# Graph attention over 8,192 entities: second part of the entities in the adjacency's queue, guards placed anew, one bank of denominators, DMA adds in two segments

## The chip, the cores and the metric

One Trainium2 chip, 8 cores. Each core holds 1,024 of the 8,192 items (rows) and all 8,192 entities; nothing is exchanged between cores. The time is the device time of the slowest core, in microseconds.

## The reference

```python
def ref(item_embs, entity_embs, adj, W, a):        # x, entities: 8192 x 64
    scores = (item_embs @ W @ a1)[:, None] + (entity_embs @ W @ a2)[None, :]
    e = jnp.where(scores > 0, scores, 0.2 * scores)
    e = jnp.where(adj > 0, e, NEG_BIG)             # adj 8192 x 8192, int32
    attention = softmax(e, axis=1)
    h = attention @ entity_embs + item_embs
    return elu(h)
out = layernorm(x + ref(x, ...), axis=-1)
```

## The kernel before, in words

**Tiles and stages.** A core treats 65 tiles of 127 entities (one of the 128 partitions is kept for a guard row) by 1,024 items. `SEGMENTS` groups them in five stages (the code calls them segments): tiles 0-1, 2-11, 12-23, 24-40 and 41-64. T24 is tile 24. Scores are bounded by a guard for each item and stage, which is the largest of that stage's edge codes; it replaces the maximum of the softmax, and the stages are joined at the end by scales.

**One tile's way.** GpSimd's queue loads the adjacency in 19 pieces, cast from int32 to bf16 (L383). DVE turns a tile's entries to codes (`find_code`, L768), folds pairs of tiles into a running maximum (`find_largest`, L784), and both halves at the end of a stage (`fold_largest`, L792). PE turns the maximum (L549), DVE reduces it (L804) and makes the guard in four small steps, PE spreads it (L557), ACT keeps it as a row (L435). For each tile PE then adds code and guard into a bank of scores (L577, and L583 on a stage's first tiles, until a DMA has put the row into the codes). A tile "by ACT" has a relu before this (L412) and an exponential behind it (L419); a tile "by DVE" has one DVE step (`make_expo`, L826) and an exponential (L422). `ON_ACT` sets the share of tiles by ACT in each stage. Two tiles later PE weighs the entities by the probabilities (`weigh`, L597), and for each pair of tiles adds up the denominators (`add_up`, L613).

**The order.** Each engine has its own fixed order of work. `USES` is the list of the users of the three rotating score banks, and PE and ACT walk through it: the tiles, the turn of the maxima of stage s+1 behind tile `FIRST[s+1]-LEADS[s]`, the spreading of the guard, the turned sums of the stage before. DVE walks through the tiles as well; between them it takes the steps towards the next guard (codes, maxima, fold) in equal parts from `steps_to_guard`.

**The entities.** They lie in SBUF in two parts (`T_TILES`): tiles 0-23 and 24-64. t is the entities' part of the score (`find_t`, L712 to L719: products, sums, least value), from which `find_w` makes the codes' weights. The second part is loaded by SP's queue once piece 2 of the adjacency (tiles 5-9) has landed (`ENT_AFTER_PIECE`), its t is found among the steps to the third guard, ahead of tile 20's code (`T_AT`), its least value is spread by PE ahead of the turn for stage 2, and `find_w` follows behind the third guard.

**The denominators.** One PSUM bank, `acc_den`, is summed per stage, copied out by ACT (L449), turned by PE (`turn_den`, L630), kept (L455) and joined by DVE in stage 4 (`join_dens`, L887 to L891). In stage 4, seven of the twelve pairs are not added up by PE; GpSimd's queue copies or adds their probabilities into three sums by DMA (L390, L394), and PE adds these up at the end (`add_up_sums`, L623).

Of the kernel before, what the change touches and what calls it, by code (L numbers as in the profile page):

```python
# [13 lines left out]
P = 128  # L14
# [45 lines left out]
def build_program(n_rows, n_entities, n_features):  # L60
# [60 lines left out]
    with ExitStack() as ctx:  # L121
# [53 lines left out]
        den_parts = sb_t("den_parts", [P, S - 1, CB * 4])  # L175
        den_seg = sb_t("den_seg", [P, S, RB])
# [26 lines left out]
        def spare(q):  # L203
# [4 lines left out]
                  for at in range(SUM_BASE, SUM_BASE + 2 * ACCUMULATORS, 2)]  # L208
# [47 lines left out]
        den_added = [sem(f"den_added{q}") for q in range(ACCUMULATORS)]  # L256
# [768 lines left out]
```

## Time and profile before

| | us |
|---|---|
| median of 3 runs (lowest, highest) | 201.56 (200.77, 202.32) |
| the profiled execution's own time | 200.64 |
| its span, slowest core (core 1) | 199.1 |
| spans of the eight cores | 196.7 to 199.1 |
| busy: PE, ACT, DVE, POOL | 151.5, 136.0, 129.9, 32.8 |

A page shows one execution on its slowest core. PE is TensorE's matmuls, DVE VectorE, ACT ScalarE, POOL GpSimd, SP SyncE. "Idle before" is the time an engine stood still ahead of an instruction, with the one that released it behind the arrow. In a timeline, neighbours of one kind are merged; matmuls are pipelined, so the step from one start to the next is shorter than the duration shown, and an x4 counts two weight loads and two matmuls.

### The profile page before, as it was taken

Reading aid. Unit: us, or ns where it says so; the run is one execution under the profiler, and the core shown is the slowest. Engines: PE = TensorE matmul, PEld = TensorE weight load, DVE = VectorE, ACT = ScalarE, POOL = GpSimd, SP = SyncE. Lnnn points to the kernel's source line nnn. Section 1 sums busy time; section 2 is a strip of 40 time slices with the busy share of each in tenths; the row PEclk is TensorE's granted clock in tenths of the full one; section 3 lists DMA queues with packets and bytes.
Section 4 is the critical chain, followed back from the end, with each engine's and each line's share of the span. In section 5 each row is a group of like instructions: output and inputs, shape, how many; then the busy total and the mean of one; then the engine's idle time right before and its main releaser. Section 6 shows DMA issues by size and latency. Waiting matters only on the chain.

```text
span 199.1 us, 2870 instructions; the slowest of 8 cores (196.7 to 199.1 us)
## 1 busy us (share of the span) xinstructions
PE 151.5 (76%) x785; PEld 39.2 (20%) x785; DVE 129.9 (65%) x255; ACT 136.0 (68%) x144; POOL 32.8 (16%) x51
## 2 busy tenths in 40 slices
PE   1405340289997699969999999899999989999700
PEld 0104100211312122312213212221133212222200
DVE  3296679648997897978948695731224494760494
ACT  2003124278897988767999998779899999994210
POOL 7940000000000000000000000000587733600000
PEclk9999999999999999999999999999999999999975
DMA  4999999999999999999999500000579994990001
GB/s 61 200 168 174 163 173 229 222 175 174 184 165 180 173 164 179 178 177 166 186 169 175 106 0 0 0 2 11 211 194 188 195 199 87 193 208 5 3 0 54
DMA packets 5738, 27.34 MB, mean 137 GB/s; under 512 B 892, under 2 KB 986, under 8 KB 4442
## 3 DMA queue, kind: packets, MB, share of 16 engines
q0 software_dynamic: 4752, 24.38, 68.2%
q1 hardware_dynamic: 826, 2.77, 5.6%
q8 instruction: 7, 0.11, 0.2%
q14 instruction: 9, 0.07, 0.2%
q10 hardware_dynamic: 144, 0.00, 0.0%
HBM read 36.49 MB, written 0.26 MB: 185 GB/s over the span
## 4 chain that ended last, share of the span: by engine, by line
PE 45%; DMA 21%; DVE 18%; issue 10%; ACT 2%; POOL 2%; DVEq 1%; another core or an unknown queue 0%; ACTq 0%; POOLq 0%
DMA mask<-adj 21%; PE acc L597 20%; PE z L577 11%; PE acc_den L613 8%; DVE largest L784 4%; DVE mask L768 3%; POOL mask L383 2%; DVE t_raw L716 2%; DVE largest L712 2%; PE z L583 1%; ACT probs L419 1%; DVE largest L792 1%; PE z L549 1%; PE z L630 1%; PE acc_den L623 1%
## 5 line engine op out<-in xcount | busy, mean ns | idle before, releaser
L412 ACT ACTIVATE z<-s_row,t 128x1024 f32<-128x1024 f32 x48 | 53.5, 1114 | 9.1 <-DVE t_max L804 6.0
L597 PE MATMUL acc<-probs,ent_sb 128*64 128x512 f32 x204 | 54.7, 624 | 0.2 <-ACT probs L422 0.2
L419 ACT ACTIVATE probs<-z,t 128x1024 f32<-128x1024 f32 x39 | 42.9, 1108 | 10.0 <-PE z L577 5.8
L577 PE MATMUL z<-mask,score_weights 128*128 128x512 bf16 x130 | 39.4, 396 | 4.4 <-ACT beta_row L435 3.8
L768 DVE TENSOR_SCALAR mask<-mask,w_col 128x1024 bf16<-128x1024 bf16 x65 | 28.9, 481 | 10.1 <-DMA mask<-adj 9.6
L784 DVE TENSOR_TENSOR largest<-largest,mask 128x2048 bf16<-128x2048 bf16 (+1 forms) x24 | 28.7, 1197 | 0.7 <-DVE mask L768 0.5
L613 PE MATMUL acc_den<-probs,ones 128*1 128x512 f32 x188 | 25.8, 591 | 0.0
L826 DVE SCALAR_TENSOR_TENSOR probs<-s_row,t_neg,z 128x1024 f32<-128x1024 f32 x12 | 15.3, 1278 | 15.0 <-PE z L577 15.0
L390 POOL DMA_DIRECT2D mask<-mask x3 | 1.7, 556 | 129.2 <-ACT mask L419 127.8
L422 ACT ACTIVATE probs<-probs,t_col 128x1024 f32<-128x1024 f32 x12 | 13.7, 1145 | 6.5 <-DVE probs L826 6.5
L577 PEld LDWEIGHTS z<-mask,score_weights 128*128 128x128 bf16 x130 | 8.7, 98 | 42.2 <-issue 40.0
L597 PEld LDWEIGHTS acc<-probs,ent_sb 128*64 128x64 f32 x204 | 10.7, 136 | 22.2 <-issue 22.2
L549 PE MATMUL z<-ident_bf,largest 128*128 128x128 bf16 x40 | 3.8, 254 | 14.3 <-DVE largest L792 14.3
L597 PE MATMUL acc<-mask,ent_sb 128*64 128x512 f32 x56 | 14.4, 612 | 0.1
L826 DVE SCALAR_TENSOR_TENSOR mask<-s_row,t_neg,z 128x1024 f32<-128x1024 f32 x5 | 6.4, 1279 | 11.1 <-PE z L583 8.3
L379 POOL TENSOR_TENSOR largest<-largest,ent_sb 128x320 f32<-128x320 f32 x11 | 12.8, 1163 | 0.0
L464 ACT ACTIVATE s_row<-z 128x1024 f32<-128x1024 f32 x1 | 1.0, 1025 | 14.8 <-PE z L533 14.8
L383 POOL DMA_DIRECT2D mask<-adj x19 | 10.2, 630 | 0.3 <-issue 0.3
L419 ACT ACTIVATE mask<-z,t 128x1024 f32<-128x1024 f32 x9 | 9.9, 1101 | 0.3 <-PE z L583 0.3
L804 DVE TENSOR_REDUCE t_max<-z 128x8 f32<-128x1024 f32 x5 | 6.1, 1225 | 5.1 <-PE z L549 5.1
L394 POOL DMA_DIRECT2D mask<-mask x7 | 6.6, 949 | 8.9 <-ACT mask L422 6.3
L583 PE MATMUL z<-beta_row,ones_bf 1*128 1x512 bf16 x36 | 7.6, 421 | 0.0
(116 smaller groups left out, 118.1 us busy)
## 6 DMA issues: line engine op xcount, KB each, us to landing
mask<-adj POOLq DMA_DIRECT2D x8, 1280.0 KB, 76.2
mask<-mask POOLq DMA_DIRECT2D x10, 512.0 KB, 4.9
mask<-adj POOLq DMA_DIRECT2D x4, 768.0 KB, 35.7
mask<-probs POOLq DMA_DIRECT2D x4, 512.0 KB, 7.4
mask<-adj POOLq DMA_DIRECT2D x3, 512.0 KB, 25.5
ent_sb<-ent SPq DMA_DIRECT2D x1, 1312.0 KB, 15.3
mask<-adj POOLq DMA_DIRECT2D x1, 1024.0 KB, 76.4
ent_sb<-ent SPq DMA_DIRECT2D x1, 768.0 KB, 7.6
```

The source lines that it names most:

```text
L379: nc.gpsimd.tensor_tensor(ent_parts, before, ent_sb[:, k:k + CHUNK, :], ALU.add).then_inc(ent_added, 1)
L383: pool.dma_start(mask[:, at:end, :], adj[c, :, i:i + end - at, :]).then_inc(adj_in[q], 16)
L412: nc.scalar.activation(scores(u % Z_SLOTS), s8_row[:], ACT.Relu, bias=t_8[:, k:k + 1]).then_inc(relu_made, 1)
L419: ins = nc.scalar.activation(probs_of(k), scores(slot), ACT.Exp, bias=t_2[:, k:k + 1])
L422: ins = nc.scalar.activation(probs_of(k), probs_of(k), ACT.Exp, bias=t_col[:, k:k + 1])
L577: mm = pe.matmul(z[:, slot, half], score_weights[:], mask[:, k, half_cols(half)], start=not BY_ACT[k], stop=True, skip_group_check=True)
L583: mm = pe.matmul(z[:, slot, half], ones_bf[at:at + 1, :], beta_row[at:at + 1, s % 2, :], start=False, stop=True, skip_group_check=True)
L597: mm = pe.matmul(acc[half * F:(half + 1) * F, :], ent_sb[:, k, :], probs_of(k)[:, half_cols(half)], start=(k == FIRST[s]), stop=(k == FIRS ...
L613: mm = pe.matmul(acc_den[at:at + 1, :], ones[:, 0:1], probs_of(q)[:, half_cols(half)], start=(PAIR[q] == FIRST_ADDED_UP[s]), stop=True, sk ...
L768: nc.vector.tensor_scalar(mask[:, k, :], mask[:, k, :], 0.0, w_col[:, k:k + 1], ALU.is_gt, ALU.mult).then_inc(code_made, 1)
L784: nc.vector.tensor_tensor(to, before, mask[:, first:last + 1], ALU.max).then_inc(largest_made, 1)
L826: nc.vector.scalar_tensor_tensor(out=probs_of(k), in0=s8_row[:], scalar=t_neg8[:, k:k + 1], in1=scores(Z_OF[k]), op0=ALU.max, op1=ALU.add) ...
```

## The change

Five things at once:

- **Entities.** The second part (tiles 24-64) is loaded by GpSimd's queue, issued right behind piece 7 of the adjacency (tiles 20-22) and ahead of piece 8 (tile 23). SP no longer loads it.
- **Its t** is found by DVE behind the third guard (tiles 12-23), a block a tile; the least value has a use of its own (`MIN`) of a score bank behind tile 9, and the codes of stage 3 begin behind it. `find_w` is split: weights first, shifts and biases later. For the first part, the items' part of the score is found behind the first fold.
- **Leads and shares.** `LEADS` goes from [1, 3, 6, 5] to [1, 7, 6, 6]: the turn for stage 2 stands behind T5 and not T9, that for stage 4 behind T35 and not T36. `ON_ACT[0]` makes tile 1 one by ACT.
- **Denominators.** All five stages add into rows of one bank through `pick` (one column of ones of five for each stage), so one copy, one turn and one join at the end stand for five.
- **DMA adds.** Pairs 4, 5 and 6 of stage 3 (T32 to T37) go into two sums by DMA as well, with one pair more of room for probabilities; at the end there are five sums and not three. Slots are taken by the least recently used.

```diff
-ON_ACT = [0.34, 1, 0.67, 0.75, 0.6]
-LEADS = [1, 3, 6, 5]
+ON_ACT = [0.6, 1, 0.67, 0.75, 0.6]
+LEADS = [1, 7, 6, 6]
-T_AT = [0, 20]
+MIN_AT = [0, -3]
-ENT_AFTER_PIECE = [0, 2]
+ENT_AFTER_PIECE = [0, 7]
-ADDED_PAIRS = [0, 1, 2, 3, 4, 7, 8]
-ACCUMULATORS = 3
-LATE_PAIRS = 4
+ADDED_PAIRS = [[], [], [], [4, 5, 6], [0, 1, 2, 3, 4, 7, 8]]
+ACCUMULATORS = [0, 0, 0, 2, 3]
+LATE_PAIRS = [0, 0, 0, 1, 4]
...
+        MIN_USES = {FIRST[FIRST.index(T_TILES[q]) - 1] + MIN_AT[q]: q for q in range(1, PARTS)}
...
-            for part in range(1, PARTS):
-                sp.wait_ge(adj_in[ENT_AFTER_PIECE[part]], 16)
-                load_ent(part)
...
                 pool.dma_start(mask[:, at:end, :], adj[c, :, i:i + end - at, :]).then_inc(adj_in[q], 16)
+                for part in range(1, PARTS):
+                    if q == ENT_AFTER_PIECE[part]:
+                        tiles = slice(T_PARTS[part], T_PARTS[part + 1])
+                        pool.dma_start(ent_sb[:, tiles], ent[:, tiles]).then_inc(ent_in[part], 16)
...
+            for k in ADDED:
+                if SEG[k] < S - 1:
+                    add_probs(k)
             pool.wait_ge(beta_made, S)
...
-                if evicts:
-                    evict_den(SEG[q] - 1)
...
+                for c in range(CB):
+                    mm = pe.matmul(z[:, slot, 0, c * P:(c + 1) * P], part_min[:, part:part + 1].broadcast_to([P, P]), ident[:],
+                                   start=(c == 0), stop=(c == CB - 1), is_transpose=True)
...
-                        mm = pe.matmul(acc_den[at:at + 1, :], ones[:, 0:1], probs_of(q)[:, half_cols(half)],
-                                       start=(PAIR[q] == FIRST_ADDED_UP[s]), stop=True, skip_group_check=True)
+                        mm = pe.matmul(acc_den[at:at + S, :], pick[:, s, :], probs_of(q)[:, half_cols(half)],
+                                       start=(PAIR[q] == 0), stop=True, skip_group_check=True)
...
-            def join_dens():
+            def count_no_edge():
+
+                nc.vector.tensor_scalar(den_seg[:, S], no_edge[:], float(M), None, ALU.mult)
...
                 if not BY_ACT[k]:
                     make_expo(k)
+                if k - 1 in MIN_USES:
...
+                    keep_min(part, USES.index((MIN, part)) % Z_SLOTS)
+                    find_w(part)
+                    shift_s(part)
+                    find_biases(part)
```

## Rows read from the trace of the kernel before

**Rows 1.** The page's busy tenths in 40 slices of 4.98 us each.

```profile
PE   1405340289997699969999999899999989999700
...
ACT  2003124278897988767999998779899999994210
...
GB/s 61 200 168 174 163 173 229 222 175 174 184 165 180 173 164 179 178 177 166 186 169 175 106 0 0 0 2 11 211 194 188 195 199 87 193 208 5 3 0 54
```

**Rows 2.** The page's chain that ended last, shares of the span.

```profile
PE 45%; DMA 21%; DVE 18%; issue 10%; ACT 2%; POOL 2%; DVEq 1%; another core or an unknown queue 0%; ACTq 0%; POOLq 0%
```

**Rows 3.** Stage 3: busy us (instructions) of PE, PEld, DVE, ACT, POOL; clock; DMA share; GB/s.

```profile
98.00:135.00 37.00, 36.05 (x200) 8.46 (x196) 25.27 (x42) 33.74 (x36) 0.00 (x0) 1.00 0.40 69
```

**Rows 4.** The page's DMA issues: KB each, us to landing.

```profile
mask<-adj POOLq DMA_DIRECT2D x8, 1280.0 KB, 76.2
...
ent_sb<-ent SPq DMA_DIRECT2D x1, 1312.0 KB, 15.3
```

**Rows 5.** Timeline of DVE, 26 to 87 us (start, us, line, [idle before]).

```profile
26.36 0.88 DVE L768 TENSOR_SCALAR mask<-mask,w_col 128x1024 bf16<-128x1024 bf16 x2 [2.56 <-DMA mask<-adj]
...
29.08 1.27 DVE L826 SCALAR_TENSOR_TENSOR probs<-s_row,t_neg,z 128x1024 f32<-128x1024 f32 x1
...
46.86 0.49 DVE L768 TENSOR_SCALAR mask<-mask,w_col 128x1024 bf16<-128x1024 bf16 x1 [0.76 <-DMA mask<-adj]
...
48.79 1.22 DVE L712 TENSOR_TENSOR largest<-ent_sb,wa 128x1024 f32<-128x1024 f32 x1
...
55.81 0.20 DVE L719 TENSOR_REDUCE part_min<-t_raw 128x1 f32<-128x41 f32 x1
...
67.04 2.07 DVE L768 TENSOR_SCALAR mask<-mask,w_col 128x1024 bf16<-128x1024 bf16 x5
...
78.28 0.88 DVE L768 TENSOR_SCALAR mask<-mask,w_col 128x1024 bf16<-128x1024 bf16 x2 [1.06 <-DMA mask<-adj]
...
86.05 0.69 DVE L792 TENSOR_TENSOR largest<-largest 128x1024 bf16<-128x1024 bf16 x1
```

**Rows 6.** The group of the maxima by line and shape (busy, mean ns).

```profile
L784 DVE TENSOR_TENSOR largest<-largest,mask 128x2048 bf16<-128x2048 bf16 x23 | 28.0, 1219 | 0.7 <-DVE mask L768 0.5
```

**Rows 7.** Timeline of PE, 36 to 87 us.

```profile
36.16 1.01 PE L549 MATMUL z<-ident_bf,largest 128*128 128x128 bf16 x8 [8.82 <-DVE largest L792]
...
41.17 1.01 PE L577 MATMUL z<-mask,score_weights 128*128 128x512 bf16 x2 [0.94 <-ACT beta_row L435]
...
42.65 1.98 PE L597 MATMUL acc<-probs,ent_sb 128*64 128x512 f32 x4
...
51.15 1.04 PE L613 MATMUL acc_den<-probs,ones 128*1 128x512 f32 x8
...
62.63 0.61 PE L549 MATMUL z<-ident_bf,largest 128*128 128x128 bf16 x8 [1.14 <-DVE largest L792]
...
69.25 0.59 PE L577 MATMUL z<-mask,score_weights 128*128 128x512 bf16 x2 [1.83 <-ACT beta_row L435]
...
86.89 0.61 PE L549 MATMUL z<-ident_bf,largest 128*128 128x128 bf16 x8 [1.88 <-DVE largest L792]
```

**Rows 8.** Timeline of PE, 98 to 127 us.

```profile
108.79 0.66 PE L630 MATMUL z<-ident,den_sb 128*128 128x128 f32 x4
...
126.46 0.61 PE L549 MATMUL z<-ident_bf,largest 128*128 128x128 bf16 x8 [0.95 <-DVE largest L792]
```

**Rows 9.** Timeline of DVE, 121 to 158 us.

```profile
121.31 1.28 DVE L826 SCALAR_TENSOR_TENSOR probs<-s_row,t_neg,z 128x1024 f32<-128x1024 f32 x1 [1.94 <-PE z L577]
...
156.91 1.51 DVE L887 TENSOR_TENSOR den_seg<-den_parts 128x32 f32<-128x32 f32 x1 [2.19 <-ACT scale L490]
```

**Rows 10.** Timeline of PE in stage 4.

```profile
161.16 0.59 PE L577 MATMUL z<-mask,score_weights 128*128 128x512 bf16 x2 [0.44 <-ACT probs L419]
```

**Rows 11.** Timeline of all engines, the tail.

```profile
181.97 1.46 PE L623 MATMUL acc_den<-mask,ones 128*1 128x512 f32 x10
...
186.42 0.17 DVE L940 TENSOR_REDUCE den_seg<-z 128x8 f32<-128x16 f32 x1 [8.17 <-PE z L630]
```

More of the change, by code:

```diff
@@ L255, in build_program @@
         probs_used = sem("probs_used")
-        den_added = [sem(f"den_added{q}") for q in range(ACCUMULATORS)]
+        den_added = [sem(f"den_added{q}") for q in range(ADDING_SUMS)]
+        summed = sem("summed")
         den_evicted = sem("den_evicted")
@@ L325, in wait_slot_free @@
                     engine.wait_ge(ent_kept, 1)
+                elif kind == MIN:
+                    engine.wait_ge(min_kept, q + 1)
                 elif BY_ACT[q]:
@@ L336, in wait_probs_free @@
                 for q in [q for q in ADDED if PAIR[q] == before]:
-                    n = ADDED.index(q)
-                    engine.wait_ge(den_added[n % ACCUMULATORS], 16 * (n // ACCUMULATORS + 1))
+                    engine.wait_ge(den_added[SUM_OF[q]], 16 * (TURN[q] + 1))
+                last_summed = [q for q in SUMMED if PAIR[q] == before][-1:]
+                for q in last_summed:
+                    engine.wait_ge(summed, SUMS_MADE[q])
         @block.sync
@@ L541, in sum_entities, with spread_s @@
                           ).then_inc(ent_summed, 1)
+            def spread_s():
+                pe.wait_ge(s_made, 1)
+                for b in range(RB):
+                    mm = pe.matmul(scores(0)[:, b * P:(b + 1) * P], s8_col[:, b:b + 1].broadcast_to([P, P]), ident[:],
+                                   start=(b % CB == 0), stop=(b % CB == CB - 1), is_transpose=True)
+                mm.then_inc(s8_spread, 1)
             def turn_largest(s, slot):
-                if s + 1 < S and T_PART_OF[s + 1] > T_PART_OF[s]:
-                    spread_min(T_PART_OF[s + 1], slot)
-                    pe.wait_ge(min_kept, T_PART_OF[s + 1] + 1)
                 pe.wait_ge(largest_folded, s + 1)
@@ L607, in add_up @@
                 pair = [k] if SLOT[k] % 2 == 0 else [k - 1, k]
-                if pair[0] == FIRST[s] and s > 0:
-                    pe.wait_ge(den_evicted, s)
                 for q in pair:
@@ L654, in _ @@
                         weigh(q - LAG)
-                        if ENDS_PAIR[q - LAG] and q - LAG not in ADDED:
+                        if ENDS_PAIR[q - LAG] and q - LAG not in ADDED + SUMMED:
                             add_up(q - LAG)
@@ L676, in _ @@
                     elif kind == SUMS:
-                        if q + 1 < S:
-                            turn_den(q, slot)
                         turn_acc(q, slot)
@@ L681, in _ @@
                         sum_entities(slot)
+                    elif kind == MIN:
+                        spread_min(q, slot)
         @block.vector
@@ L753, in _ @@
+            for n in range(len(T_BLOCKS[0]) + 1):
+                find_t(0, n)
             dve.wait_ge(x_in, 16)
@@ L933, in _ @@
                     step(*where)
+            for k in range(KT - SUM_LAG, KT):
+                if k in SUMMED:
+                    sum_probs(k)
             for step, where in joins:
```

263 lines of the change are left out of this document (156 added, 107 removed).

## The prediction

> **What bounds the kernel now.** I read the slices first [rows 1]. The queue moves some 175 GB/s until 113 us and then almost nothing; PE and ACT are thin until 40 us and near full from there to 183 us. So there are two stretches: up to 40 us the first two guards wait for the adjacency, and from 40 us PE sets the pace, with ACT close beside it (in stage 3 PE is busy 36.1 and ACT 33.7 of 37.0 us) [rows 3]. The chain of waits says the same: PE 45%, DMA 21%, DVE 18% [rows 2]. Next I looked on PE's timeline for stalls behind 40 us. There are few: 1.14 us ahead of the turn for stage 2, 1.83 ahead of T12, 1.88 ahead of the turn for stage 3 [rows 7], 0.95 ahead of that for stage 4 [rows 8]. Each is a wait for a guard, and so for DVE and the adjacency behind it. The change moves these guards, so the question is where PE stands when each is ready.
>
> **Head: 1.2 us gained.** DVE finds the first codes and the first guard about 1 us sooner, but then stands 2.56 us before T5's code, for piece 2 to land at 26.36 [rows 5]: nothing is gained. If that cover were gone it would be worth that 1 us. Behind it `make_expo` of T1 goes from DVE to ACT. It lies on the way to the second guard: 29.08 to the next step, 1.2 us [rows 5]. ACT is idle there [rows 1]. The turn at 36.16 and T2's scores at 41.17 [rows 7] come 1.2 us sooner; T2 starts at 40.0.
>
> **The turn for stage 2, behind T5: a new stall.** PE's work up to T5 ends at 52.12 in the old kernel (the denominators' step at 51.15 lasts 0.97 to the next start) [rows 7]; now at 50.9. When is this guard's maximum ready? It needs all codes up to T23. A tile is 1280 KB / 5 = 0.262 MB in SBUF [rows 4], at 175 GB/s 1.5 us [rows 1]. Piece 2 (up to T9) lands at 26.36 and T18 and T19 at 46.86 [rows 5]: 20.5 us for ten tiles that need 15.0, so the 1312 KB of entities [rows 4] cost the queue 5.5 us. Now they stand behind T22: T22 lands at 26.4 + 13 x 1.5 = 45.9, the entities at 51.4, T23 at 52.9. Then DVE has its code (0.49), a maximum (1.22) and the fold (0.69), with the small gaps between them 2.6 us [rows 5, 6]. PE turns at 55.6: it stands 4.7 us where it stood 1.1.
> The entities' load is issued by POOL, which is free behind its 19 issues; only pieces 8 and later are behind it, and only T23 is wanted soon.
> The Trainium skill (DMA: Bandwidth & Descriptors, "Issuing engines are not separate DMA queues") says that transfers started by different engines run on the same 16 DMA engines and interleave. The trace agrees: the load from SP's queue took 15.3 us to land, beside the pieces [rows 4]. By that rule the move saves no bytes, it only chooses who waits.
>
> **PE at the slower pace behind it: 2.0 us.** After 8.82 us idle, the eight turns took 1.01 us, after 1.14 us idle 0.61; two score matmuls 1.01 at 41.17 and 0.59 at 69.25; two weighings 1.98 at 42.65 [rows 7] where the usual one is about 1.08. That is the level of 1.2 GHz against 2.4, though the column of the granted clock stays at 1.00. The old kernel's start at 41.17 lost 2.0 us by it (0.4 on the scores, 0.9 on the weighing, and at the same ratio an estimated 0.7 on its guard rows and the next scores). Bounds for a stall of 4.7 us: 0 (as after 1.83 us) and 2.0 (as after 8.82). I take 2.0.
> The Trainium skill (TensorE: Matmul & The Clock Gate, "Why this matters for your kernels") says that PE-idle gaps between bursts drop the array to its half rate; by it the 2.0 holds, without it my sum is 1.3 us less (below).
>
> **From there to T12.** The old kernel needs 52.12 to 61.49 for T6 to T9, and 62.63 to 67.42 for turn, T10, T11 and the spreading [rows 7]: 14.2 us. One `turn_den` goes (0.5) [rows 8]; three transposes more in `MIN` come (0.3, from the same row). T12 starts at 55.6 + 14.0 + 2.0 = 71.6, old 69.25: 2.3 late. The 1.83 us ahead of T12 are gone, the guard being long ready.
>
> **The turn for stage 3: 1.6 us late.** `find_t` takes 48.79 to 55.99, 7.2 us [rows 5]; it moves from ahead of the third guard to behind it. From the turn at 62.63 to stage 3's first code at 67.04 it took 4.4 us [rows 5, 7], 1.5 of it the nine small steps of `find_w`, so a guard is made 2.9 us after its turn, at 58.5, and t is there at 65.7; but `MIN` stands behind T9 on PE, 55.6 + 9.4 + 2.0 = 67.0. With spreading, least value and the weights, shifts and biases (2.7 us, an estimate: 1.5 for nine small steps, more waits among them now, 0.9 for the four transposes and the least value) the codes of stage 3 begin at 69.7, old 67.04. From there to the end of the fold it was 19.7 us, 1.06 of it a wait for a landing at 78.28 [rows 5], which is hidden now. The turn comes at 86.9 + 2.7 - 1.1 = 88.5, old 86.89. PE, at 86.8, stands 1.7. So T24 is 1.6 to 2.0 late; I take 1.8.
>
> **Stage 3: 2.6 us gained.** `turn_den` goes: 0.5. Six tiles are no longer added up: 3 x 0.97 = 2.9 of PE [rows 7]. But ACT is busy 33.7 of 37.0 us here [rows 3] and gets back only one copy of a bank and one small step. The turn for stage 4 hangs on `make_expo` of T35, at 121.31 [rows 9]: now 121.31 + 1.8 - 0.5 = 122.6, then 1.28, a maximum and the fold: turned at 125.9, old 126.46 [rows 8]. But T36 now lies behind the turn (0.54 + 1.01): +1.0; two pairs' denominators behind it are gone: -1.9. T41 starts 0.9 early by PE, 0.8 by ACT's row of relu and exponential (1.1 each). From +1.8 to -0.8. The six DMAs are issued by POOL between 120 and 135 us, when the adjacency has landed [rows 1] and before T41's; in the bound they cost 0, or up to one landing if a slot is waited for.
>
> **Stage 4 and the tail: nothing.** `turn_den` -0.5. `join_dens` (1.51 us and three small ones, behind a wait of 2.19 for ACT) [rows 9] leaves DVE; it delays the next `make_expo`, and PE stands 0.44 us for the exponential behind it at 161.16 [rows 10], with 0.17 shortly before: -0.6. At the end five sums stand for three: six matmuls of 0.25 from 181.97 on become ten [rows 11], +0.9; PE is the last engine there, nothing hides them. DVE's tail has one small step more, 0.3 from start to start [rows 11]. Other changes (five columns for one in the denominators' weights, a one-time `pick`, the guard's split steps) I cost at 0: weight loads of one and of 64 columns both lie beside matmuls, and DVE is 65% busy. Uncovered they would be 0.05 us a pair, 1 us in all.
>
> **The sum.** T41 -0.8, stage 4 -0.5 -0.6, tail +0.9 +0.3: -0.7 us. Against the profiled execution's 200.64 that is 199.9. The median of the runs lies 0.9 higher, 201.56, which gives 200.9. What a measurement of this kernel can tell from no change is about 1%, 2 us.
>
> **The rivals.**
> (A) As summed, 200.9: 40%.
> (B) Faster: T23 does not wait for all of the entities, and its maximum is ready before PE is at 50.9. For: the packets of neighbours in a queue may overlap. Against: landings here follow the bytes. Then no stall and no slow pace: T12 at 65.5, codes of stage 3 at 64.5. Next late is the adjacency: T40 lands near 80, fold at 82.3, T24 4.4 us early; the last tiles land near 115 as now [rows 1], so stage 4's turn is ready at 119.5 at best. In all -6: 195.2. 15%.
> (C) PE keeps its pace through the stall. `MIN` then waits for t (65.7, not 67.0), so 1.3 us come back: 199.6. 15%.
> (D) Slower: the entities' 1.34 MB go through GpSimd's queue at the pace of its cast tiles, 175 GB/s, 7.7 us and not 5.5. The queue's rate for plain copies isn't in the trace before 139 us. T23 then lands at 55.1, and all three guards behind it move by 2.2: 203.1. It decides from a landing of about 54. 18%.
> (E) The change doesn't do what it says in stage 3: ACT is the bound there, or a DMA add holds a slot, and the 2.6 becomes 1: 202.5. 12%.
>
> **How the numbers follow.** Faster by over 1% (under 199.5): B, half of C (8), the lower edge of A (9): 32%. Slower by over 1% (over 203.6): two fifths of D, an edge of E and of A: 22%. Within: 46%. The range reaches to near B below and past D above, 196.0 to 204.0; outside lie most of B and the far end of D, with some 20%.
>
> **What would show it.** The head: turn for stage 1 at 35.0. The stall: PE idle 4 to 5 us ahead of the turn near 55.6, released by DVE's fold, T23's code near 52.9; the matmuls behind it at about 1.0. T12 near 71.6, T24 near 100.2, T41 near 134.6. ACT nearly without idle from T32 on. If T23's code runs before 50 us, B is right and my queue is wrong; if after 54, D.

## The result, and the profile after

The changed kernel takes **202.5 us** (median of 20 runs, 201.59 to 204.63), the kernel before 201.87 in 20 runs beside it (200.74 to 203.13). The ratio is **1.0042, 95% interval 1.0023 to 1.0060**: slower by 0.4%, a difference smaller than the 1% that I had called measurable, but resolved here. A second set of 12 runs gave 1.0049 (1.0028 to 1.0070). The forecast was 200.9 against 201.56, a ratio of 0.997. The profiled execution has a span of 200.7 us and a time of its own of 202.28, where before had 199.1 and 200.64: +1.6. That is more than the runs show (0.6 us between these medians, 1.2 in the second set), since the profiled execution of the kernel before, at 200.64, was faster than any of its 20 runs.

The page of the kernel after. Its slices, of 5.02 us each, with the granted clock, answer [rows 1]:

```profile
PE   1323360399379899979999998799999999999700
...
ACT  2000751366329999876999998899799999992210
PEclk9999999999969999999999999999999999999975
...
PE 38%; DMA 23%; issue 14%; DVE 11%; ACT 9%; POOL 3%; DVEq 1%; ACTq 0%; POOLq 0%
...
ent_sb<-ent POOLq DMA_DIRECT2D x1, 1312.0 KB, 45.5
```

There is a new hole in PE at 50 to 55 us (3 tenths), with a granted clock of 0.6 in the slice behind it. ACT has 3 and 2 tenths at 50 to 60 us. In the chain, PE has fallen from 45% to 38% and ACT risen from 2% to 9% [rows 2]. The second part of the entities now lands 45.5 us after its issue, the pieces ahead of it included.

DVE of the slowest core (start, us, line, idle before), against [rows 5]:

```profile
26.43 0.88 DVE L818 TENSOR_SCALAR mask<-mask,w_col 128x1024 bf16<-128x1024 bf16 x2 [3.12 <-DMA mask<-adj]
...
46.02 0.49 DVE L818 TENSOR_SCALAR mask<-mask,w_col 128x1024 bf16<-128x1024 bf16 x1 [2.16 <-DMA mask<-adj]
...
53.45 0.49 DVE L818 TENSOR_SCALAR mask<-mask,w_col 128x1024 bf16<-128x1024 bf16 x1 [3.89 <-DMA mask<-adj]
...
55.44 0.69 DVE L842 TENSOR_TENSOR largest<-largest 128x1024 bf16<-128x1024 bf16 x1
...
70.38 0.87 DVE L818 TENSOR_SCALAR mask<-mask,w_col 128x1024 bf16<-128x1024 bf16 x2
```

The head's cover holds: piece 2 lands at 26.43, 26.36 before. T23's code waits 3.89 us for its landing behind the entities and runs at 53.45. Stage 3's codes begin at 70.38.

PE of the same core, against [rows 7, 8]:

```profile
35.03 1.01 PE L581 MATMUL z<-ident_bf,largest 128*128 128x128 bf16 x8 [6.39 <-DVE largest L842]
...
40.11 1.01 PE L609 MATMUL z<-mask,score_weights 128*128 128x512 bf16 x2 [0.94 <-ACT beta_row L472]
...
56.28 1.01 PE L581 MATMUL z<-ident_bf,largest 128*128 128x128 bf16 x8 [4.10 <-DVE largest L842]
57.08 1.06 PE L609 MATMUL z<-mask,score_weights 128*128 128x512 bf16 x2
...
67.46 0.65 PE L558 MATMUL z<-ident,part_min 128*128 128x128 f32 x4
...
70.16 0.59 PE L609 MATMUL z<-mask,score_weights 128*128 128x512 bf16 x2 [0.62 <-ACT z L449]
...
72.67 0.60 PE L609 MATMUL z<-mask,score_weights 128*128 128x512 bf16 x2
...
89.22 0.61 PE L581 MATMUL z<-ident_bf,largest 128*128 128x128 bf16 x8 [1.24 <-DVE largest L842]
...
100.65 0.60 PE L609 MATMUL z<-mask,score_weights 128*128 128x512 bf16 x2
...
126.66 0.61 PE L581 MATMUL z<-ident_bf,largest 128*128 128x128 bf16 x8 [1.74 <-DVE largest L842]
...
135.54 0.59 PE L609 MATMUL z<-mask,score_weights 128*128 128x512 bf16 x2
```

The four turns are the L581 rows, at 35.03, 56.28, 89.22 and 126.66; T2, T12, T24 and T41 start at 40.11, 72.67, 100.65 and 135.54. In the kernel before, T24 started at 98.31 and T41 at 135.36. So 2.34 us are lost by T24, all but 0.2 of them come back by T41, and the rest of the loss arises behind it. The tail, all engines, against [rows 11]:

```profile
182.47 2.32 PE L656 MATMUL acc_den<-mask,pick 128*5 128x512 f32 x18
...
187.60 1.08 PE L629 MATMUL acc<-probs,ent_sb 128*64 128x512 f32 x4
...
191.10 1.63 DVE L1035 SCALAR_TENSOR_TENSOR probs<-z,scale,mask 128x64 f32<-128x64 f32 x8 [0.17 <-DVE mask L1031]
```

An x4 of L629 is the weighing of one tile, which the profile records as four matmuls; its weight loads have rows of their own, on PEld. The last weighing begins at 187.60, 186.24 before: +1.36. The final sums on DVE begin 1.79 us later than before (191.10 against 189.31).

### The profile page after: what moved, and what is told of

Read it like the earlier page. It is cut to its first block, busy times and chain, and to the rows that moved or that the text cites. A ratio compares the mean times of both kernels' runs of the same rounds, so it can differ in the third digit from the quotient of the medians.

```text
span 200.7 us, 2785 instructions; the slowest of 8 cores (198.2 to 200.7 us)
## 1 busy us (share of the span) xinstructions
PE 151.3 (75%) x759; PEld 39.2 (20%) x759; DVE 128.5 (64%) x254; ACT 134.6 (67%) x137; POOL 38.0 (19%) x58
## 3 DMA queue, kind: packets, MB, share of 16 engines
q1 hardware_dynamic: 682, 1.42, 3.5%
## 4 chain that ended last, share of the span: by engine, by line
PE 38%; DMA 23%; issue 14%; DVE 11%; ACT 9%; POOL 3%; DVEq 1%; ACTq 0%; POOLq 0%
DMA mask<-adj 23%; PE acc L629 16%; PE z L609 8%; PE acc_den L643 8%; ACT probs L456 4%; DVE mask L818 3%; POOL mask L408 2%; DVE largest L834 2%; ACT z L449 2%; PE acc_den L656 1%; PE z L615 1%; PE z L581 1%; DVE largest L842 1%; ACT mask L456 1%; DVE probs L1035 1%
## 5 line engine op out<-in xcount | busy, mean ns | idle before, releaser
L449 ACT ACTIVATE z<-s_row,t 128x1024 f32<-128x1024 f32 x49 | 54.5, 1115 | 16.3 <-DVE t_max L854 13.3
L629 PE MATMUL acc<-probs,ent_sb 128*64 128x512 f32 x188 | 51.5, 638 | 0.2 <-ACT probs L459 0.2
L456 ACT ACTIVATE probs<-z,t 128x1024 f32<-128x1024 f32 x37 | 40.7, 1104 | 8.1 <-PE z L615 5.3
L418 POOL DMA_DIRECT2D mask<-probs x2 | 1.2, 601 | 109.1 <-ACT probs L456 108.8
L643 PE MATMUL acc_den<-probs,pick 128*5 128x512 f32 x156 | 21.7, 593 | 0.0
L878 DVE SCALAR_TENSOR_TENSOR probs<-s_row,t_neg,z 128x1024 f32<-128x1024 f32 x10 | 12.8, 1277 | 12.6 <-PE z L609 11.8
L629 PE MATMUL acc<-mask,ent_sb 128*64 128x512 f32 x72 | 18.8, 612 | 0.4 <-ACT mask L459 0.2
L878 DVE SCALAR_TENSOR_TENSOR mask<-s_row,t_neg,z 128x1024 f32<-128x1024 f32 x6 | 7.7, 1280 | 14.7 <-PE z L615 8.6
L581 PE MATMUL z<-ident_bf,largest 128*128 128x128 bf16 x40 | 4.2, 271 | 16.8 <-DVE largest L842 16.8
L456 ACT ACTIVATE mask<-z,t 128x1024 f32<-128x1024 f32 x12 | 13.1, 1102 | 2.1 <-PE z L615 1.3
L629 PEld LDWEIGHTS acc<-probs,ent_sb 128*64 128x64 f32 x188 | 10.2, 139 | 21.3 <-issue 21.3
L404 POOL TENSOR_TENSOR largest<-largest,ent_sb 128x320 f32<-128x320 f32 x11 | 12.8, 1163 | 0.0
L459 ACT ACTIVATE probs<-probs,t_col 128x1024 f32<-128x1024 f32 x10 | 11.4, 1142 | 1.4 <-DVE probs L878 1.4
L615 PE MATMUL z<-beta_row,ones_bf 1*128 1x512 bf16 x36 | 7.9, 433 | 0.0
## 6 DMA issues: line engine op xcount, KB each, us to landing
ent_sb<-ent POOLq DMA_DIRECT2D x1, 1312.0 KB, 45.5
```

What stands on the lines that cost most here:

```text
L404: nc.gpsimd.tensor_tensor(ent_parts, before, ent_sb[:, k:k + CHUNK, :], ALU.add).then_inc(ent_added, 1)
L449: nc.scalar.activation(scores(u % Z_SLOTS), s8_row[:], ACT.Relu, bias=t_8[:, k:k + 1]).then_inc(relu_made, 1)
L456: ins = nc.scalar.activation(probs_of(k), scores(slot), ACT.Exp, bias=t_2[:, k:k + 1])
L459: ins = nc.scalar.activation(probs_of(k), probs_of(k), ACT.Exp, bias=t_col[:, k:k + 1])
L615: mm = pe.matmul(z[:, slot, half], ones_bf[at:at + 1, :], beta_row[at:at + 1, s % 2, :], start=False, stop=True, skip_group_check=True)
L629: mm = pe.matmul(acc[half * F:(half + 1) * F, :], ent_sb[:, k, :], probs_of(k)[:, half_cols(half)], start=(k == FIRST[s]), stop=(k == FIRS ...
```

## The experiments

From one profile to the next the adjacency lands 1 to 2 us earlier or later. So I read **differences between milestones**, found on each core and then the median over the eight cores of one profile. In this table T12, T24 and T41 stand for the first guard-row matmul of the tile (L583, in the changed kernel L615), which comes 0.54 us behind the start of its scores. "Stage 3" is T24 to T41; "stage 4" is T41 to the last weighing; the times are us from the span's start. The ratios are to the kernel before, with 95% intervals. The experiments ran in four sets on three chips, each set beside the kernel before.

| kernel | ratio | idle ahead of turn for stage 2 | T12 | T24 | stage 3 | stage 4 |
|---|---|---|---|---|---|---|
| before | 1 | 1.1 | 69.0 | 97.1 | 37.1 | 50.3 |
| after | 1.0042 (1.0023 to 1.0060) | 3.8 | 71.9 | 99.9 | 34.9 | 51.5 |
| c_after_again | 1.0049 (1.0028 to 1.0070) | 5.3 | 73.2 | 101.2 | 34.9 | 51.5 |
| e1 | 0.9998 (0.9964 to 1.0032) | 1.5 | 69.5 | 99.8 | 34.9 | 51.5 |
| e2 | 1.0095 (1.0064 to 1.0127) | 4.9 | 73.1 | 101.2 | 36.1 | 50.4 |
| e3 | 1.0036 (1.0010 to 1.0061) | 1.5 | 73.0 | 100.9 | 34.9 | 51.5 |
| e4 | 1.0037 (1.0011 to 1.0062) | 5.8 | 73.8 | 101.8 | 34.9 | 50.4 |
| e5 | 1.0322 (1.0269 to 1.0374) | 4.9 | 73.3 | 101.4 | 38.2 | 51.2 |
| e6 | 1.0132 (1.0094 to 1.0170) | 5.6 | 73.5 | 102.6 | 35.2 | 51.5 |
| e7 | 1.0013 (0.9985 to 1.0041) | 1.7 | 69.6 | 98.8 | 36.6 | 50.3 |
| e8 | 1.0000 (0.9967 to 1.0033) | 1.1 | 70.0 | 99.4 | 34.8 | 51.7 |
| e9 | **0.9935 (0.9906 to 0.9964)** | 1.3 | 69.9 | 99.8 | 34.8 | 50.0 |
| e10 | 0.9998 (0.9968 to 1.0027) | 1.9 | 69.3 | 99.8 | 34.9 | 50.4 |
| e11 | 0.9996 (0.9965 to 1.0027) | 2.0 | 69.6 | 98.6 | 37.1 | 50.4 |
| e12 | 0.9988 (0.9952 to 1.0024) | 1.1 | 69.9 | 99.4 | 36.6 | 49.1 |
| e13 | 1.0028 (0.9994 to 1.0062) | 1.1 | 70.1 | 99.1 | 37.1 | 51.2 |
| e14 | 1.0058 (1.0017 to 1.0100) | 1.1 | 69.7 | 99.6 | 37.8 | 50.0 |

In some rows the cores do not agree, and the median hides it. In e8 and e9 stage 3 is 34.8 us on five cores and 36.3 to 36.4 on three, in e13 stage 4 is 51.2 on five and 50.6 on three, and in e5 stage 4 is 51.2 on five and 52.3 to 52.8 on three. In e14 stage 3 is 37.5 to 39.0. For e8 and e9 the cause stands at the end of this document.

A second thing has to be known to read the ratios. The time of an execution is longer than the span of its slowest core, by 1.5 to 1.6 us on average for nearly every kernel here, the kernel before among them. For e4 and e10 it is 1.9, and for e2 2.4; these three stay within 0.15 us of that in all their runs. For e5, e7 and e12 it wavers around 1.9 to 2.2. No profile shows what happens outside the spans, so the cause is open, but a ratio of these kernels holds up to 0.9 us that is none of their stages'.

**c_after_again: the changed kernel, unedited**, so that the experiments have a twin.

> The changed kernel itself, beside the next three on one chip. Both theories: a ratio of 1.002 to 1.006 as before.

203.91 us against 202.67. The stall is 5.3 us in this profile and 3.8 in the first, yet stages 3 and 4 last the same to 0.1 us. That is how well the differences repeat.

**e1: the entities behind T23**, on the changed kernel.

```
-ENT_AFTER_PIECE = [0, 7]
+ENT_AFTER_PIECE = [0, 8]
```

> The changed kernel with the entities' second part issued behind piece 8 (T23) and not ahead of it. Theory 1 (the guard for stage 2 waits for T23, and T23 for the entities): T23's code runs near 48 and not 53.5 us, the stall ahead of the turn for stage 2 falls from 4.1 us to under 1 us, PE does not fall to the slower pace, T24 starts 4 to 5 us sooner, near 96; stage 4's turn then hangs on the last landings (115) and on T35, and the whole is 3 to 5 us faster than the changed kernel, a ratio to the kernel before of 0.98 to 0.99. Rival (the way over t, MIN and the weights sets stage 3's guard anyway, now that the entities land later by one tile): the stall goes but T24 stays near 100, and the ratio stays at 1.004.

The median is 202.85, the ratio 0.9998: half a per cent better than the twin, and no faster than before. The stall shrank to 1.5 us and T12 came at 69.5, but T24 stayed near 99.8. What took its place is seen on core 1, the slowest; DVE first:

```profile
71.91 0.49 DVE L818 TENSOR_SCALAR mask<-mask,w_col 128x1024 bf16<-128x1024 bf16 x1 [1.51 <-DMA mask<-adj]
...
80.19 0.88 DVE L818 TENSOR_SCALAR mask<-mask,w_col 128x1024 bf16<-128x1024 bf16 x2 [1.61 <-DMA mask<-adj]
```

and PE:

```profile
88.80 0.61 PE L581 MATMUL z<-ident_bf,largest 128*128 128x128 bf16 x8 [3.21 <-DVE largest L842]
...
89.83 1.98 PE L629 MATMUL acc<-probs,ent_sb 128*64 128x512 f32 x4
```

The codes of stage 3 begin sooner and then wait 1.51 and 1.61 us for landings; PE reaches the next turn early and stands there 3.21 us. Behind it PE runs at the slower pace: 1.98 us for a tile's weighing that usually takes 1.08. So the gain is lost in two steps. Against the changed kernel's first profile T12 is 2.4 us sooner, but the turn for stage 3 only 1.0 (86.9 against 88.0): the entities' bytes are in the queue in either place, and the landings take back 1.4. From that turn to T24 it then takes 13.5 us in the median, 12.0 on every core of the changed kernel: 1.5 us more, by the pace. The Trainium skill (DMA: Bandwidth & Descriptors, "Issuing engines are not separate DMA queues") says that transfers interleave on the same 16 DMA engines whichever engine started them; the landings agree, with 53.45 for T23 behind the entities and waits of 1.5 and 1.6 us later on when they stand behind T23.

**e2: the changed kernel without added pairs in stage 3.**

```
-ADDED_PAIRS = [[], [], [], [4, 5, 6], [0, 1, 2, 3, 4, 7, 8]]
-ACCUMULATORS = [0, 0, 0, 2, 3]
-LATE_PAIRS = [0, 0, 0, 1, 4]
+ADDED_PAIRS = [[], [], [], [], [0, 1, 2, 3, 4, 7, 8]]
+ACCUMULATORS = [0, 0, 0, 0, 3]
+LATE_PAIRS = [0, 0, 0, 0, 4]
```

> The changed kernel without the DMA adds of stage 3: PE adds up T32 to T37 itself, three sums at the end again. Theory 1 (the adds save PE 2.9 us of which ACT lets through some 1.7, and the two more sums cost 0.9 at the end): stage 3 takes 1 to 2 us more from T24 to T41, the tail 0.9 less, and the whole is 0 to 1 us slower than the changed kernel, ratio 1.004 to 1.009. Rival (ACT is the bound in stages 3 and 4, and what PE saves only turns into waits for ACT): the stage costs nothing more and the tail's 0.9 us is gained, ratio 0.999 to 1.001.

204.72, ratio 1.0095. Stage 3 is 1.2 us longer than the twin's, stage 4 1.2 us shorter for the two sums that it has no need of; by milestones that is nothing, by the measured time the adds are worth 0.5%. The two readings differ by what lies outside the spans. The slowest core's span averages 202.3 us in e2 and 202.4 in the twin; the time is 2.4 us above it in e2 and 1.5 in the twin, and that 0.9 is the 0.5%. By spans the adds are worth nothing, and by neither reading are they what makes the change slower.

**e3: PE kept busy in the stall.** 16 matmuls stand ahead of the third turn; the turn overwrites what they write, and nothing is left out.

```
+                if s == 2:
+                    for n in range(16):
+                        pe.matmul(z[:, slot, n % HALVES], score_weights[:], mask[:, FIRST[1], half_cols(n % HALVES)],
+                                  start=True, stop=True)
```

> The changed kernel with 16 matmuls of 512 columns ahead of PE's wait for stage 2's maximum; their results are overwritten and nothing reads them. At 0.216 to 0.25 us each they fill 3.4 to 4 us of the stall of 4.1. Theory 1 (the stall costs 4.1 us and the slower pace behind it some 1.5 to 2 more): turn, scores and weighing behind it take 0.6, 0.6 and 1.08 us and not 1.01, 1.06 and 1.84, T12 comes 1 to 1.5 us sooner, and the whole gains 0.5 to 1.3 us, ratio 0.998 to 1.002. Rival (the way over t and DVE sets stage 3's guard, so PE's pace there is hidden): T12 sooner, T24 and the end unchanged, ratio 1.004.

The pace behind the stall came back, on the slowest core:

```profile
57.29 0.61 PE L585 MATMUL z<-ident_bf,largest 128*128 128x128 bf16 x8 [2.13 <-DVE largest L846]
57.73 0.59 PE L613 MATMUL z<-mask,score_weights 128*128 128x512 bf16 x2
...
60.59 0.59 PE L613 MATMUL z<-mask,score_weights 128*128 128x512 bf16 x2 [0.66 <-ACT z L449]
...
65.56 0.59 PE L613 MATMUL z<-mask,score_weights 128*128 128x512 bf16 x2 [0.62 <-ACT z L449]
```

The turn takes 0.61 and the scores 0.59, where the changed kernel has 1.01 and 1.06. But PE then waits 0.66 and 0.62 us for ACT. From turn to T12 it took 16.5 us on every core, against medians of 16.9 and 17.1 with the slow pace: 0.4 to 0.6 us, at most 0.9 on one core. It is not made up later: from T12 to the turn for stage 3 it takes 16.0 us in all three profiles, and from the turn for stage 2 to the last weighing 130.9 to 131.0 us in e3 and 130.9 to 131.8 in the first profile of the changed kernel. T24 stayed near 101 only because this profile's turn itself came late (56.4). In the time (1.0036 against 1.0042 and 1.0049) half a us can't be told. So the slow pace cost 0.4 to 0.6 us, and passed it on. It cost no more because PE waits for ACT there at either pace (on the two cores shown here and above, 1.9 us in sum from turn to T12 in e3, 0.9 in the changed kernel). ACT makes a relu for every tile of stage 1; in the changed kernel's profile it waits 6.87 us with the first relu behind the turn, for the guard's maximum:

```profile
58.71 1.12 ACT L449 ACTIVATE z<-s_row,t 128x1024 f32<-128x1024 f32 x1 [6.87 <-DVE t_max L854]
```

**e4: half of stage 4's tiles by ACT**, not 0.6, on the changed kernel.

```
-ON_ACT = [0.6, 1, 0.67, 0.75, 0.6]
+ON_ACT = [0.6, 1, 0.67, 0.75, 0.5]
```

> The changed kernel with ON_ACT of stage 4 at 0.5 and not 0.6: three tiles more go by DVE's one step and not by ACT's relu. ACT does some 3.2 us less in stage 4, DVE 3.8 us more of its 30 idle ones. Theory 1 (in stage 4 ACT takes turns with PE as the bound; the PE time that the one bank of denominators saves is lost in waits for ACT): the waits of PE at 142, 152, 157 and 161 us shrink and the whole gains 0.5 to 1.5 us, ratio 0.997 to 1.002. Rival (DVE's waiting for the scales, 2.0 us at 157, holds the exponentials back): with more tiles by DVE the wait hits more of them, no gain or a loss, ratio 1.004 or above.

Stage 4 is 1.1 us shorter in the profile (50.4 against 51.5) on all eight cores, the ratio 1.0037 to the twin's 1.0049: within their intervals. By time it is inconclusive, and 0.4 us more than in the twin lies outside the spans. PE's recorded idle time in stage 4 hardly changes (1.3 us in the changed kernel, 1.1 here), so the 1.1 us is not PE waiting less for ACT; what it is, e12 and e13 show.

**e5: a step for each code again ahead of the later guards**, `LEADS = [1, 7, 5, 4]` for `[1, 7, 6, 6]`.

> The changed kernel with LEADS [1, 7, 5, 4] and not [1, 7, 6, 6]: the turn for stage 3 stands one tile later on PE (behind T19), that for stage 4 two tiles later (behind T37); DVE has the same work to spread over one and two tiles more. Theory 1 (PE's stalls of 1.2 and 1.7 us ahead of these turns lie on the path, since the maxima are ready at a time that DVE and the landings set): the turns run at the same time as before with one and two tiles more behind them, T24 1 to 1.5 us sooner, T41 1.5 to 2.5 us sooner, the whole 1 to 2.5 us faster than the changed kernel, ratio 0.992 to 0.999. Rival (the steps are spread by tiles, so a later turn only lets DVE find its maximum later): the stalls stay as they are, ratio 1.004.

209.43, ratio 1.0322. The turn for stage 4 came at 131.5 and not at 126.7, and stage 3 took 3.3 us more. Part of it, on the slowest core, is a wait of PE in the middle of that stage:

```profile
111.59 0.68 PE L609 MATMUL z<-mask,score_weights 128*128 128x512 bf16 x2 [1.97 <-DMA mask<-beta_row]
112.19 3.50 PE L629 MATMUL acc<-mask,ent_sb 128*64 128x512 f32 x8
```

It waits for a DMA of the row, and then the weighing of two tiles takes 3.50 us, where it usually takes 1.94. Which of the two leads brings this was not taken apart.

**e6: three quarters of stage 2 by ACT**, `ON_ACT[2]` 0.75 for 0.67, to free DVE ahead of the turn for stage 3.

> The changed kernel with ON_ACT of stage 2 at 0.75 and not 0.67: T15, T19 and T23 go by DVE and not T15, T18 and T21, so DVE makes one step of 1.2 us less on its way from stage 3's first code (70.4 us) to the fold (89.1). Theory 1 (that way is DVE's own work without a gap, and sets T24): the turn comes 1.0 to 1.2 us sooner, if PE is there, PE's stall of 1.24 falls to near 0, T24 1.2 us sooner, ratio 0.998 to 1.001. Rival (the landings set it): DVE waits for T35's piece near 78 to 80 us instead, the turn gains under 0.4 us, ratio 1.004.

205.61, ratio 1.0132. The turn came without idle, but the wait is now behind it, on PE:

```profile
96.79 0.59 PE L609 MATMUL z<-mask,score_weights 128*128 128x512 bf16 x2 [1.81 <-ACT z L449]
```

**e7: one bank of denominators alone**, on the kernel before (no `turn_den` per stage, no `join_dens`; order, entities, guards and adds as before).

```
-            def evict_den(s):
+            def evict_den():
...
-                if evicts:
-                    evict_den(SEG[q] - 1)
...
-            evict_den(S - 1)
+            evict_den()
```

> The kernel before with only the one bank of denominators: no copies, turns and joins of denominators for stages 0 to 3. Theory 1 (in stage 4 PE and ACT take turns as the bound, and PE's stalls for guards take up the rest): of four turns of 0.5 us, four copies of 0.5 us and the join, at most 0.5 us reaches the end, ratio 0.998 to 1.001; T41 0 to 0.5 us sooner, T41 to the last weighing as long as before within 0.3 us. Rival (my sum before: each turn_den saves PE 0.5 us and the join 0.6): 1.0 to 2 us faster, ratio 0.990 to 0.995.

203.29, ratio 1.0013 (0.9985 to 1.0041), stage 4 50.3 in both: **the bank alone is worth nothing there**, and I had forecast 1.1 us. Elsewhere it takes and gives as well: stage 3 is 0.4 us shorter, and from the last weighing to the end of the span it takes 13.5 us for 12.8.

**e8: the bank and the adds in stages 3 and 4**, on the kernel before (the lists of e2's diff as the changed kernel has them; order as before).

> The kernel before with the one bank and the DMA adds in stages 3 and 4; entities, t, LEADS and ON_ACT as before. Theory 1 (the changed order of entities, t and guards costs the 0.8% between e2 and e7, the adds give 0.4% back): ratio 0.994 to 0.999, T24 as in the kernel before, T24 to T41 35 to 36 us and not 37.05, T41 to the last weighing 51 to 51.6 and not 50.4. Rival (the loss lies in the adds and the two sums more, not in the order): ratio 1.003 or above.

202.59, ratio 1.0000. e8 is the changed kernel less its new order and less tile 1 by ACT. So these cost 0.4 to 0.5% with the adds, each ratio being known to 0.2 to 0.3%; without them, e2 against e7, 0.8%, of which 0.5 us lies outside the spans.

**e9: e8 with half of stage 4 by ACT.**

```
-ON_ACT = [0.34, 1, 0.67, 0.75, 0.6]
+ON_ACT = [0.34, 1, 0.67, 0.75, 0.5]
```

> As e8 with ON_ACT of stage 4 at 0.5. Theory 1 (in stage 4 ACT holds PE; e4 took 1.1 us from T41 to the last weighing by this): 0.5 to 1.1 us under e8, ratio 0.990 to 0.996. Rival (e4's shorter stage was that one profile's): no difference from e8.

201.32 against 202.57, **ratio 0.9935 (0.9906 to 0.9964): it beats both kernels**. Stage 4 is 1.7 us shorter than in e8.

**e10: e1 and e4 together**, on the changed kernel.

> The changed kernel with e1's order (entities behind T23) and e4's share of stage 4 together. Theory 1 (the two lie one behind the other on the path): ratio 0.994 to 1.001, T41 to the last weighing near 50.4. Rival (the adjacency's landings set stages 3 and 4, so neither counts): 1.000 to 1.004 as each alone.

202.42, ratio 0.9998: what e1 gives, and again nothing by time for the share, though stage 4 is 50.4. The spans show the share. Over all cores of all runs they average 198.9 us here and 199.8 in e1 (the kernel before 199.7 and 199.6 beside them). The spans of the slowest core average 200.7 and 201.3 us; 0.4 of these 0.6 us are lost again outside the spans.

**e11: tile 1 by ACT**, `ON_ACT[0]` 0.6 for 0.34, alone on the kernel before.

> The kernel before with only T1 by ACT. Theory 1 (stage 1 starts 1.2 us sooner, but the turns for stages 2 and 3 hang on t's way and on the landings): the turn for stage 1 1.0 to 1.2 us sooner, T24 within 0.4 us of before, ratio 0.998 to 1.002. Rival (my sum: the 1.2 us go through to the end): ratio 0.993 to 0.996.

202.73, ratio 0.9996. The turn for stage 1 is at 34.8, before 35.4 (35.7 to 36.0 in the other profiles of that order), T12 and T24 are where e7 has them. The head's 1.1 us end at the turn for stage 2, which waits for landings and DVE.

**e12: the bank and half of stage 4 by ACT**, no added pairs in stage 3. **e13: the half alone**, on the kernel before.

> The kernel before with the one bank and ON_ACT of stage 4 at 0.5, DMA adds as before. Theory 1 (ACT holds PE in stage 4, and PE's saving shows once ACT is eased): 0.5 to 1.2 us under e13, ratio 0.989 to 0.994. Rival (the bank is worth nothing anywhere): the same as e13.

> The kernel before with ON_ACT of stage 4 at 0.5 alone. Theory 1 (in the kernel before, ACT and PE take turns as the bound in stage 4, PE standing only 0.6 us): ratio 0.994 to 0.999, T41 to the last weighing 0.3 to 1 us shorter than 50.4. Rival (only PE binds there): ratio 1.000.

e12: 202.16, ratio 0.9988, stage 4 49.1. e13: 203.22, ratio 1.0028, stage 4 51.2. With e7 and before this is a square for stage 4: 50.3 with neither, 50.3 with the bank, 51.2 with the half, 49.1 with both. e13 shows why, here on its core 5: DVE, ACT and PE in order of time.

```profile
158.18 0.17 DVE L891 SCALAR_TENSOR_TENSOR den<-no_edge,den 128x8 f32<-128x8 f32 x1
...
158.59 1.28 DVE L826 SCALAR_TENSOR_TENSOR probs<-s_row,t_neg,z 128x1024 f32<-128x1024 f32 x1 [0.24 <-DVE den L891]
...
159.96 1.15 ACT L422 ACTIVATE probs<-probs,t_col 128x1024 f32<-128x1024 f32 x1 [1.87 <-DVE probs L826]
161.25 1.08 PE L597 MATMUL acc<-probs,ent_sb 128*64 128x512 f32 x4 [1.42 <-ACT probs L422]
```

L891 is the last step of `join_dens`. The next `make_expo` starts behind it, ACT waits 1.87 us for that, and PE 1.42 us for ACT. In e12 the same `make_expo` starts behind no join (its core 3), and ACT's step comes without a wait:

```profile
157.08 1.28 DVE L818 SCALAR_TENSOR_TENSOR probs<-s_row,t_neg,z 128x1024 f32<-128x1024 f32 x1 [1.55 <-PE z L572]
...
159.27 1.15 ACT L423 ACTIVATE probs<-probs,t_col 128x1024 f32<-128x1024 f32 x1
```

On these cores stage 4 is 49.1 us against 51.2. By the steps from one start to the next, the group of weighings that meets the join takes 3.5 us in e13 and 1.9 in e12, and stage 3's `turn_den`, 0.5 us, is in e13 alone: together the 2.1. On three cores of e13 the join's steps end 0.6 us sooner, PE waits 0.83 and not 1.42, and the stage is 50.6.

The half has a second effect, which has nothing to do with ACT. PE's code takes the scores of a tile by DVE in one go with those of the tile ahead of it, and then weighs two tiles in one go. With the share of 0.5 that is the rule, on all cores of e4, e9, e10, e12 and e13. Two of PE's groups in e12:

```profile
155.62 1.28 PE L572 MATMUL z<-mask,score_weights 128*128 128x512 bf16 x4
...
156.83 1.94 PE L592 MATMUL acc<-probs,ent_sb 128*64 128x512 f32 x8
```

From start to start, two tiles' weighings take 1.87 us in one go and 1.01 each alone, two tiles' scores 0.97 and 0.535 each. In stage 4, e7 has five such double weighings and six double scores, e12 nine and eight: 0.8 us of the 1.2 between them, so 0.8 us comes from PE's own order and some 0.3 from shorter waits. In e13 the same 0.8 us is there too, and the join's 1.6 outweighs it. No run changes PE's order without the share.

**e14: e9 with 0.7 of stage 3 by ACT.**

> As e9 with ON_ACT of stage 3 at 0.7 too, one tile more by DVE there. Theory 1 (the adds' saving in stage 3 is held by ACT as well): T24 to T41 0.5 to 1 us shorter than e9's 35.0, ratio 0.989 to 0.993. Rival (the turn for stage 4 hangs on DVE's steps, and one step of 1.2 us more makes it later): T24 to T41 as long or longer, ratio 0.994 or above.

204.16, ratio 1.0058. The turn for stage 4 comes with 0.17 us of idle time, 1.9 in e9, but the guard's own steps on DVE then stand ahead of a `make_expo` (slowest core, DVE, ACT, PE):

```profile
129.83 1.28 DVE L845 SCALAR_TENSOR_TENSOR probs<-s_row,t_neg,z 128x1024 f32<-128x1024 f32 x1 [0.36 <-issue]
...
131.21 1.15 ACT L450 ACTIVATE probs<-probs,t_col 128x1024 f32<-128x1024 f32 x1 [3.34 <-DVE probs L845]
...
133.50 1.01 PE L599 MATMUL z<-mask,score_weights 128*128 128x512 bf16 x2 [3.00 <-ACT z L440]
```

ACT waits 3.34, PE 3.00 and starts again at the slow pace (1.01): 3 us more in stage 3.

## Why the prediction was wrong, point by point

The time lies in the range, but the sign is wrong. The forecast of -0.7 us became +0.6 and +1.2 in the two sets of runs, and +1.6 by the two profiled cores, from which the points below are read.

**Head: right, to 0.1 us.** The turn for stage 1 was forecast at 35.0 and came at 35.03; T2 at 40.0, came at 40.11. I carried the 1.2 us no further than the stall, and e11 shows that this was right.

**The stall and T23: right.** Forecast T23's code at 52.9, a stall of 4.7 and the turn at 55.6; the trace has 53.45, 4.10 and 56.28. Rivals B (before 50 us) and D (landing from 54 on) are out for this profile. In c_after_again T23's code runs at 52.2 to 54.6, past D's sign on two cores, but it comes 5.0 to 7.7 us behind the landing ahead of it, and D's rate would need 9.2 (7.7 for the entities and 1.5 for T23).

**The slower pace, 2.0 us: the mechanism right, the size wrong.** The pace did halve behind the stall, but e3 puts it at 0.4 to 0.6 us. What I missed is that ACT makes all tiles of stage 1 and stood 6.87 us for the maximum; PE waits for its relus either way. T12 came at 72.67 for 71.6, and that it came so near is luck: at the full pace I had 14.0 us from the turn to T12, and e3, which has that pace, takes 16.0, with 1.9 of waits for ACT that my sum did not have. They stand in for the 1.5 us by which the pace was too dear. Rival C's condition, a full pace, was made in e3 and gave 0.4 to 0.6, not its 1.3 us.

**T24 late by 1.8: nearly right, with the same luck in it.** 2.34 on the profiled core. Over the cores, the five profiles with the new order and nothing changed ahead of T24 but e3's matmuls (after, c_after_again, e2, e3, e4) have T24 at 99.9 to 101.8, the eight with the old order (before, e7 to e9, e11 to e14) at 97.1 to 99.8: means 101.0 and 99.0, so 2.0. Only the profile of before is under 98.6.

**Stage 3 gains 2.6: 2.2.** T24 to T41 is 34.89 us, 37.05 before. ACT is close to its bound and PE too:

```profile
101.00:136.00 35.00, 32.91 (x170) 7.87 (x168) 24.49 (x41) 32.69 (x33) 4.65 (x6) 1.00 0.68 137
```

ACT is busy 32.69 of 35. Rival E, that only 1 us would come, is not what happened.

**Stage 4, -0.5 -0.6: this is the step that failed**, and the largest miss, 1.4 us. From T41 to the denominators' step ahead of the tail it was 45.76 us before (135.36 to 181.12) and 46.08 after (135.54 to 181.62). PE's groups in these stretches (busy, mean ns, idle before), first of before:

```profile
L597 PE MATMUL acc<-mask,ent_sb 128*64 128x512 f32 x56 | 14.4, 612 | 0.1
L577 PE MATMUL z<-mask,score_weights 128*128 128x512 bf16 x48 | 13.6, 382 | 0.6 <-ACT probs L419 0.4
...
L630 PE MATMUL z<-ident,den_sb 128*128 128x128 f32 x4 | 0.7, 286 | 0.0
```

and of after:

```profile
L629 PE MATMUL acc<-mask,ent_sb 128*64 128x512 f32 x56 | 14.7, 612 | 0.4 <-ACT mask L459 0.2
L609 PE MATMUL z<-mask,score_weights 128*128 128x512 bf16 x48 | 13.7, 381 | 0.9 <-ACT probs L456 0.4
```

`turn_den`'s 0.7 us (0.5 from start to start) are gone, and idle ahead of the weighings and scores has grown by 0.3 each, in small waits: the saving turned into waits. e7 shows it without the rest: PE's steps there lose the 0.5 us of `turn_den` and gain 0.4 us of waits ahead of scores and weighings. The 0.44 us for the exponential [rows 10], which I laid on `join_dens`, stands in the trace of after too, ahead of PE's scores at 161.65, with no join there. The view in which I could have seen it is stage 3's sum, which I had cut for ACT, applied to stage 4: from 145 to 170 us of the kernel before, PE is busy 24.2 of 25 us and ACT 24.1. In the changed kernel ACT works without a wait from 145.7 to 170 us. The square of e7, e12 and e13 shows both halves of the miss. At 0.6 of the tiles by ACT the bank alone gives nothing. At 0.5, `turn_den` is worth its full 0.5 us, and there the join is on the path and costs 1.6; the share alone, which gives 0.8 us by PE's order, loses 0.9 in all, and both together gain 1.2 us.

**The tail, +0.9 and +0.3: right.** From the denominators' step to the last weighing 5.98 us (181.62 to 187.60), before 5.12 (181.12 to 186.24): +0.86. From there to the final sums 3.50 against 3.07: +0.43.

**The sum again**, from the profiled core: T24 +0.5 over the forecast, stage 3 +0.4, stage 4 +1.4, tail +0.1, in all 2.4, which takes -0.7 to +1.7; the trace has +1.6 to +1.8. The profile of before lies early at T24, so the first term is the least certain. Of these only the parts of stage 4 and of the slow pace were tried by themselves on the chip; the 0.4 of stage 3 was not taken apart. Left open are what lies in the time outside the spans and why it is longer in e2, e4 and e10, and whether e1's place of the entities would pay with other leads; the latter wasn't tried.

## What to carry to other kernels

Where two engines are busy nearly all of a stretch, work taken from one can be worth nothing until the other is relieved too; try both together before either is written off (stage 4 gained nothing by the bank alone, lost 0.9 by the half alone, and gained 1.2 by both). A share of tiles that moves between engines can change a third engine's order as well: count PE's groups before the gain is put down to relief. A transfer moved within a full queue changes which guard waits (e1): follow it through every later wait, and through PE's pace behind that wait, before its gain is counted. What an addition spares in the loop must be set against its sum at the end, where nothing hides it (here 1.2 to 1.9 us off stage 3, on cores at the full pace, against 0.9 to 1.4 more in stage 4, by e2, e8 and e9 beside the kernels without it).

## What the runs showed of the hardware

PE's pace behind a gap. Windows of 5 us behind the stall (the clock is the third number from the end), first of after, then of e3, where the sixteen matmuls fill the stall up to 55.16:

```profile
55.00:60.00 5.00, 3.72 (x15) 1.44 (x16) 3.25 (x8) 1.29 (x2) 0.00 (x0) 0.66 1.04 176
```

```profile
55.00:60.00 5.00, 2.80 (x19) 1.19 (x18) 3.61 (x6) 0.68 (x1) 0.00 (x0) 1.00 0.99 159
```

After 4.10 us without a matmul the granted clock is 0.66 over the window, a mixture of the levels of 1.2 and 2.4 GHz, and eight turns take 1.01 us. After 2.13 us it is 1.00 and they take 0.61. The idle times of 1.24 and 1.74 us ahead of other turns were followed by 0.61 too. After 3.21 us (e1) a tile's weighing took 1.98 us, for 1.08. The Trainium skill (TensorE: Matmul & The Clock Gate, "Why this matters for your kernels") warns of the drop to the half rate behind idle gaps; the rows agree.

The length of the gap alone does not tell which pace follows. Two cores of e14's profile at the turn for stage 3, core 0 and then core 2:

```profile
85.86 1.01 PE L571 MATMUL z<-ident_bf,largest 128*128 128x128 bf16 x8 [2.42 <-DVE largest L811]
```

```profile
87.92 0.61 PE L571 MATMUL z<-ident_bf,largest 128*128 128x128 bf16 x8 [2.69 <-DVE largest L811]
```

The longer gap is followed by the full pace. In e8 and e9 the gap ahead of the turn for stage 4 is 1.9 us on every core; behind it three cores take 1.6 to 2.0 us for the next tile's weighing and five 1.08.

What a slow pace costs depends on who holds the stretch. Behind the stall for stage 2, where PE waits for ACT besides, it was 0.4 to 0.6 us. Behind the turn for stage 3, where PE holds, it is 1.6: that turn to T24 takes 12.0 us on seven cores of e7, of e11 and of e13 and 13.5 to 13.6 on the eighth, which in e11 and e13 is the slowest core of all and sets the time. In stage 3 of e8 and e9 it is 1.5 to 1.6 (the three cores above). None of this is made up before the end.
